# Value products of an attention kernel in two 64-row halves, side products in every second step

### What does this kernel compute?

```python
# x: (2, 8192, 1024)
qkv = layernorm(x) @ w_qkv                 # 16 heads of 64
q, k = rope(q), rope(k)
attn = softmax(q @ k.T * 64 ** -0.5)
x = x + (attn @ v) @ w_proj + b_proj
n = layernorm(x)
x = n + sum_e gate_e * (n @ A_e.T @ B_e.T)   # gates: top 2 of 8, from row 0
```

### Which lines change?

Each step's value products become sixteen of 64 key rows instead of eight of 128. A step is in two parts of eight: part 0 takes rows 0 to 63 of one head and rows 64 to 127 of the other, alternating between the two row tiles; part 1, the other halves, runs one step later, ahead of part 0 of the next step (at the end of a chunk in the same step, behind the sides). Two products that follow each other are for different row tiles and different output buffers. A new semaphore `o_half` orders part 1 behind part 0. In the groups of 15 steps of the first seven head pairs, the side products of an odd step move to the step ahead of it; the last head pair's side products stay where they were.

```diff
-    def spread(h, a, todo, room, least=0.0):
+    def spread(h, a, todo, room, least=0.0, pairs=0):
...
                 j = a + int(room * spent / whole)
+                j -= (j - a) % 2 * pairs
...
-            spread(h, SLOT * g + 1, todo, SLOT - 1, SLOT - 1)
+            spread(h, SLOT * g + 1, todo, SLOT - 1, SLOT - 1, 1)
...
+        o_half = sem("o_half")
...
-            def outputs(J):
+            def outputs(J, part):
...
-                if h and qc == 0 and kt % 16 == 0:
-                    e.wait_ge(d_vb[kt // 16], 16 * h)
-                if J >= NIT - 2:
-                    e.wait_ge(exp_done, J + 1)
-                if kt == 0:
-                    wait_pos(e, o_free, 2 * (J // KT))
-                for ab in range(2):
-                    for j in range(4):
+                if part == 0:
+                    if h and qc == 0 and kt % 16 == 0:
+                        e.wait_ge(d_vb[kt // 16], 16 * h)
+                    if J >= NIT - 2:
+                        e.wait_ge(exp_done, J + 1)
+                    if kt == 0:
+                        wait_pos(e, o_free, 2 * (J // KT))
+                else:
+                    e.wait_ge(o_half, J + 1)
+                for j in range(4):
+                    for half in range(2):
+                        ab = (J + part + half) % 2
+                        rows = slice(64 * half, 64 * half + 64)
                         i = e.matmul(
                             OA[ab][:, j * 65:(j + 1) * 65],
-                            PT[J % 4][:, ab * 512 + j * 128:
+                            PT[J % 4][rows, ab * 512 + j * 128:
                                       ab * 512 + (j + 1) * 128],
-                            Vb[h % 2][:, kt * VW + ab * 65:
+                            Vb[h % 2][rows, kt * VW + ab * 65:
                                       kt * VW + ab * 65 + 65],
-                            start=(kt == 0 and j == 0), stop=(kt == KT - 1),
+                            start=(kt == 0 and j == 0 and part == 0),
+                            stop=(kt == KT - 1 and part == 1),
+                            tile_position=(64 * half, 0),
                             skip_group_check=True)
-                i.then_inc(o_done, 1)
+                i.then_inc(o_done if part else o_half, 1)
...
-                if J % KT == 1:
-                    outputs(J - 1)
-                if J % KT:
-                    outputs(J)
+                kt = J % KT
+                if kt == 1:
+                    outputs(J - 1, 0)
+                if kt:
+                    outputs(J - 1, 1)
+                    outputs(J, 0)
                 for name, lo, hi in SIDE[J]:
                     side(name, lo, hi)
+                if kt == KT - 1:
+                    outputs(J, 1)
```

### What does the profiler show before the change?

One profiled execution on the slowest core, in us unless ns is written; L12 is line 12 of the kernel. 1 busy time (PEld: TensorE's weight loads), 2 busy tenths in 40 slices (PEclk: granted clock), 3 DMA queues, 4 the chain that ended last, 5 costly groups with the idle time before them and its releaser, 6 DMA issues.

```text
span 2446.8 us, 68126 instructions; the slowest of 8 cores (2439.2 to 2446.8 us)
## 1 busy us (share of the span) xinstructions
PE 2256.9 (92%) x25937; PEld 1135.4 (46%) x25937; DVE 752.4 (31%) x1701; ACT 2301.2 (94%) x2433; POOL 486.8 (20%) x395
## 2 busy tenths in 40 slices
PE   5998999999999999999999999999999889898998
PEld 2444444444444444444444444444444445444444
DVE  5885322223222322132222322232213212134425
ACT  6987999999999999999999999999999999998982
POOL 2221311122111211131112211121113113112020
PEclk9999999999999999999999999999999999999999
DMA  8997443334333433324332432333334432200012
GB/s 253 272 276 221 132 139 119 101 96 132 117 103 94 133 120 111 109 84 156 110 110 82 138 126 92 88 108 119 120 122 121 154 105 82 51 27 27 36 36 104
DMA packets 101073, 289.18 MB, mean 118 GB/s; under 512 B 26507, under 2 KB 34829, under 8 KB 83734
## 3 DMA queue, kind: packets, MB, share of 16 engines
q1 hardware_dynamic: 96438, 265.43, 33.6%
q0 software_dynamic: 4320, 19.40, 3.6%
HBM read 255.20 MB, written 40.08 MB: 121 GB/s over the span
## 4 chain that ended last, share of the span: by engine, by line
ACT 45%; PE 39%; issue 11%; DVE 2%; ACTq 1%; DMA 1%; SPq 0%; POOL 0%; DVEq 0%; POOLq 0%
ACT PT L1746 42%; PE O L831 12%; PE S L811 11%; PE PR L694 4%; PE VP L739 2%; PE PR L1000 2%; PE PR L850 1%; ACT PT L1639 1%; PE PR L884 1%; DMA x<-xb 1%; ACTq L433 1%; ACT xg L1663 1%; PE PR L703 1%; PE PTX L730 1%; DVE t L1204 1%
## 5 line engine op out<-in xcount | busy, mean ns | idle before, releaser
L1746 ACT ACTIVATE PT<-S,Mb 128x1024 bf16<-128x1024 f32 x2048 | 2084.2, 1173 | 35.9 <-PE S L814 31.6
L811 PE MATMUL S<-Qb,Kb 64*128 64x512 bf16 x2048 | 778.4, 380 | 110.3 <-ACT PT L1746 79.5
L831 PE MATMUL O<-Vb,PT 128*128 128x65 bf16 x16384 | 855.7, 195 | 3.5 <-DVE oqm L1328 2.5
L831 PEld LDWEIGHTS O<-Vb,PT 128*128 128x128 bf16 x16384 | 612.6, 98 | 463.9 <-issue 463.9
L814 PE MATMUL S<-Qb,Kb 64*128 64x512 bf16 x2048 | 795.2, 388 | 0.0
L598 POOL TENSOR_TENSOR t<-sh,sin 128x512 f32<-128x512 f32 x160 | 203.1, 1269 | 1491.0 <-DVE sh L1198 1469.2
L811 PEld LDWEIGHTS S<-Qb,Kb 64*128 64x128 bf16 x2048 | 189.4, 93 | 605.2 <-issue 585.1
L694 PE MATMUL PR<-xg,wkq 128*128 128x512 bf16 x1280 | 428.5, 383 | 1.8 <-ACT xg L1663 1.3
L1198 DVE LOAD_MASK_SELECT sh<-PR x160 | 2.2, 14 | 811.0 <-PE PR L694 802.4
L1000 PE MATMUL PR<-wp_s,xg 128*128 128x256 bf16 x1024 | 183.2, 272 | 16.1 <-DVE t L1204 15.8
L814 PEld LDWEIGHTS S<-Qb,Kb 64*128 64x128 bf16 x2048 | 189.7, 93 | 0.0
(11 more groups left out here) (172 smaller groups left out, 1167.2 us busy)
## 6 DMA issues: line engine op xcount, KB each, us to landing
xg<-xscr SPq DMA_DIRECT2D x112, 1024.0 KB, 6.1
x<-xb SPq DMA_DIRECT2D x64, 512.0 KB, 6.8
cos<-cosK SPq DMA_DIRECT2D x112, 256.0 KB, 5.5
sin<-sinK SPq DMA_DIRECT2D x112, 256.0 KB, 5.6
xscr<-xg SPq DMA_DIRECT2D x16, 1024.0 KB, 6.5
Vb<-vscr SPq DMA_DIRECT2D x28, 520.0 KB, 8.0
xres<-xb POOLq DMA_DIRECT2D x16, 512.0 KB, 3.9
out<-xp SPq DMA_DIRECT2D x16, 512.0 KB, 2.6
```

The source lines that it names most:

```text
L811: e.matmul(s[:, 0:512], k[0:64, kt * 128:(kt + 1) * 128], q[0:64, qc * 512:(qc + 1) * 512], start=True, stop=True, tile_position=(0, 0))
L831: i = e.matmul(OA[ab][:, j * 65:(j + 1) * 65], PT[J % 4][:, ab * 512 + j * 128: ab * 512 + (j + 1) * 128], Vb[h % 2][:, kt * VW + ab * 65: ...
L1746: e.activation(out=PT[J % 4][:], in_=S[J % 2][:], func=AF.Exp, bias=Mb[h % 2][:, qc:qc + 1], scale=LAM).then_inc(exp_done, 1)
```

### How fast was the old version?

| | before |
|---|---|
| median of 3 runs | 2446.6 us |
| profiled execution, span | 2446.8 us (cores 2439.2 to 2446.8) |
| mean granted TensorE clock, by core | 0.992 to 0.996 |
| TensorE products, busy | 2256.9 us (92%), 25937 instructions |
| TensorE weight loads, busy | 1135.4 us (46%) |
| ScalarE, busy | 2301.2 us (94%) |
| exponentials (L1746) | 2048, 2084.2 us |
| value products (L831) | 16384, 855.7 us |
| scores (L811, L814) | 2 x 2048, 778.4 and 795.2 us |
| chain that ended last | ScalarE 45%, TensorE 39%, issue 11% |

### What was predicted before the run?

ScalarE's exponentials, 1.010 us a step, were taken as the bound. Saving 0.021 us in some 1,500 steps (31 us, taken as 25) and 5 to 10 us in the last head pair gave 2446.6 - 32 = 2415 us, range 2397 to 2500.

### Faster or slower?

Slower: a run takes 6.4% more time than it did.

The changed kernel takes 2602.9 us, median of 5 runs (2598.0 to 2632.1), against 2446.2 us: 1.0636 times as long, 95% interval 1.0621 to 1.0652. The profiled execution spans 2596.4 us (cores 2583.2 to 2596.4), 149.6 us more than before.

What follows compares the result with a forecast made beforehand.

Steps and rivals of the forecast that it cites:

- the array's time alone: Value products, sixteen a step: with the two row tiles side by side they still need about 0.22 to 0.26 us.
- the two score buffers absorb that: Attention steps with gathered sides: about 1.4 us, the next 0.43; the score buffers were to even this out.
- the sum: Whole kernel: 0.021 us in some 1,500 steps, taken as 25 us, plus 5 to 10 in the last head pair; 2415 us.
- A change between half-row and full-row work: TensorE in attention steps: the array empties at each change; scores hold about 0.11 us, sides 0.10, beyond their columns.
- the 0.22 forecast: TensorE in two attention steps: two emptyings of the array instead of two a step, 0.22 us less, an estimate.
- the whole 0.021 us a step: Exponentials, 1.031 us against 1.010 where side work is light: the difference put down to steps with two full-width side products.
- The strongest rival to be slower: Value products: loads don't overlap, sixteen take 0.45 us a step, 0.2 more; about 2515 us; overlapping case given half the chances.

### Why was the prediction wrong?

The forecast was 2415 us, 1.3% faster, with 2397 to 2500 as the range; the kernel took 2602.9 us, 6.4% slower.

**The main cause.** Value products of half the rows are twice as many. The prediction priced them by the array's time alone, still 0.22 to 0.26 us a step, and put the longer instruction stream at nothing; that is the step that failed. The array's time came out as said, but TensorE's stream now runs dry again and again when it is refilled amid a bulk transfer, and the exponentials have no slack to catch up. The half-row products alone, with the side products in every step as before, took 2552.8 us against 2447.3, 105 us of the whole 157. TensorE's waits with nothing in the program to wait for went from 0.6 us to 59.0 in the changed kernel. The 47 of them over 0.4 us all end 2.2 to 2.7 us after an instruction block was sent, 42 of them amid more than 150 GB/s of other traffic; the kernel before has none. Cutting the 1024 KB reloads to a sixteenth took these waits to 10.6 us and the changed kernel from 2602.9 to 2552.7. It took 57 us off the half-row products alone once their chunk ends were mended (2540.6, a single execution, to 2483.6), while the same cut left the kernel before at 2444.8. Refill behind bulk transfers is thus shown for about half of the halves' cost, or a third of the whole 157 us. Chunk ends are a small part of the halves' other half, and the rest of it stays open (below).

The Trainium skill, "Runtime: NRT & Kernel Launch", section "Instruction fetch mechanics", says that instructions are fetched in blocks of 256 (16 KiB, so 64 bytes each), and that the cost of crossing a block boundary is mostly hidden. The trace agrees on the size (2.23 MB for 34816 instructions); that it is hidden holds for the kernel before and not for the one after, and there the measurement decides.

**The second cause.** The prediction said of side products gathered in one step (about 1.4 us, and 0.43 for the next) that the two score buffers absorb that. This step failed as well: with that move alone the kernel took 2507.8 us, 60 us more. Gathering brought the first value projection right behind the norm product, onto a projection buffer that VectorE was still reading. TensorE works in order, so scores behind it waited too: 29.4 us in 24 such waits, up to 1.7 us each, against 15.8 us before. That is part of the 60 us. The exponentials' idle time behind such waits grew by 21.5 us, and their short idle times behind no wait at all, mostly after a step of 1.3 us or more, by 13.4; their busy time grew by 18.0 us, as exponentials overlap only where they follow each other without a break.

**What both causes share, and the sum left out.** After a stall the scores product took 0.60 to 0.61 us, not 0.37 to 0.39: the clock was at 1.2 GHz. By the mean clock of the slowest core (two levels, so the share at the lower one is twice what is missing from 1), that is 2 x 0.024 x 2596 = 125 us, against 2 x 0.008 x 2447 = 39 us before. What this clock costs was not separated by an experiment. In the trace of the changed kernel, of the 162.5 us that exponentials stood idle, some 55 follow a wait of TensorE for instructions, 32 one at a chunk end, 32 one for a projection buffer and 17 stand behind no wait but in a stretch at the lower clock; before, of 35.9 us, they are 0.5, 2, 13 and 6 (each put down to TensorE's longest wait in the 2.5 us ahead). So the clock by itself is the smaller part, and the small reloads agree: in the changed kernel they gave back 50 us with the slowest core's mean clock at 0.975, no higher than the 0.976 without them.

**Chunk ends.** The last second part ran behind the side products, so VectorE's division started later: 18.7 us of waits against 2.5. Mending it in the halves alone gave 6 to 12 us by single executions; in the changed kernel it was not tried.

**What held.** A change between half-row and full-row work costs TensorE about 0.1 us: scores to value products fell from 0.32 to 0.22 us, and a step without side products from 0.68 to 0.47. The Trainium skill, "TensorEngine Tiling (Array Packing)", section "Key Properties", states that changing the mode drains the array; the trace fits it. The two parts of the change need each other for this gain: with side products in a step there are two such changes in it either way, and it takes 1.11 us with two side products before, after and with the halves alone. Two steps with four side products went from 2.21 to 2.01 us, the 0.22 forecast. The sum made too much of it, though. It read the whole 0.021 us a step by which the heavier stretch (1000 to 1200 us) was slower as the length of such steps; in that stretch three idle times of 0.99, 0.37 and 1.04 us, or 2.4 us, are more than half of the 4 us or so missing. The strongest rival to be slower, that weight loads of the two tiles do not overlap, was false: 16 products start within 0.23 us, as 8 did. It would have been about 2515 us; the loss came by another road.

**What stays open.** Halves with mended chunk ends and small reloads still took 36 us more than before (2483.6), with 19.4 us of issue waits, 12.9 at chunk ends and 23.1 for projection buffers left. What delays a block amid other traffic isn't shown, nor whether the stream would still run dry with the same instructions at another place relative to the reloads: an attempt to lengthen the stream alone, by satisfied waits, slowed the kernel to 4721.9 us by the waits themselves and the lower clock with them, and tells nothing on it.

### What carries over to other kernels?

Where the bounding engine runs without slack, price a change by the stalls it can cause, not only by the work of a typical step: here two steps with four side products went from 2.21 to 2.01 us, and the kernel got 6.4% slower. Count instructions as a resource; TensorE drew 16 value products a step from the same feed as 8, and bulk transfers share that feed. Before gathering side work, follow the buffer that its first product needs, since an in-order queue passes one wait on to everything behind it, and compare the heaviest step (here 1.54 us and 0.39 for its scores) with what the buffers hold (two exponentials of 1.0).

### What did the runs show of the hardware?

- Instruction blocks travel over the same DMA engines as data (352 of them, 5.77 MB, 0.9% of the engines' time in the changed kernel). All 47 issue waits over 0.4 us end 2.2 to 2.7 us after one was sent; of 117 blocks amid more than 150 GB/s 42 have such a wait behind them, of 224 others five. The longest was 4.6 us.
- Sixteen 64-row products of 65 columns, alternating between two row tiles and two output buffers, start 15 ns apart ((0.42 - 0.19) / 15); eight 128-row ones start 33 ns apart ((0.42 - 0.19) / 7).
- Going from 64-row to 128-row products or back costs about 0.10 us: half of the 0.68 - 0.47 us by which a step without side products got shorter when its two changes were gone.
- A satisfied wait is not free ahead of a small product: at the lower clock a block of eight took 1.01 us with two waits ahead of each product and 0.43 without, 0.58 / 16 = 36 ns a wait.
